# A decoder layer on one core: projecting k right behind q, ahead of the transposes of the attention weights

**Trace summary.** How to read it: one execution, slowest core, us unless ns; L and a number is a source line. 1 busy time by engine, 2 the same in 40 slices (tenths; PEclk the granted TensorE clock), 3 DMA queues, 4 the chain that set the end, 5 groups by cost and what they waited for, 6 DMA issues and landing times.

```text
span 623.0 us, 10498 instructions
## 1 busy us (share of the span) xinstructions
PE 573.4 (92%) x3592; PEld 500.4 (80%) x3592; DVE 430.4 (69%) x829; ACT 377.5 (61%) x882; POOL 429.8 (69%) x363
## 2 busy tenths in 40 slices
PE   6898898999999989989989896799999999999994
PEld 3758887988989879888878775578888888888884
DVE  3768989999889799898989978754243433333334
ACT  4599789968878686776896935274553232222323
POOL 5615856685788869974564897567897766667652
PEclk9899899999999999999999998999999999999998
DMA  6033255554676656566373665256544334433322
GB/s 242 1 116 97 72 142 125 137 127 117 173 137 145 157 142 146 152 135 147 82 215 94 137 151 132 84 156 173 151 148 103 112 111 118 111 107 107 108 55 67
DMA packets 40265, 78.40 MB, mean 126 GB/s; under 512 B 4532, under 2 KB 13116, under 8 KB 40092
## 3 DMA queue, kind: packets, MB, share of 16 engines
q1 hardware_dynamic: 34864, 60.11, 33.9%
q0 software_dynamic: 4736, 16.78, 14.1%
q10 hardware_dynamic: 620, 0.94, 0.7%
HBM read 58.94 MB, written 2.10 MB: 98 GB/s over the span
## 4 chain that ended last, share of the span: by engine, by line
PE 54%; DVE 19%; ACT 15%; issue 6%; POOL 3%; DMA 1%; SPq 0%; POOLq 0%; ACTq 0%; DVEq 0%
PE ring L1466 13%; PE ring L1467 12%; PE ring L1468 12%; DVE state L1161 5%; PE acc L1466 4%; PE acc L1468 4%; PE acc L1467 4%; ACT prob L795 2%; ACT prob L804 2%; DVE stage L1169 2%; ACT prob L793 2%; ACT prob L802 2%; DVE z_lo L1105 2%; DVE pT_lo L1105 2%; ACT q_hi L755 1%
## 5 line engine op out<-in xcount | busy, mean ns | idle before, releaser
L1387 DVE TENSOR_TENSOR over_v_hi<-over_pT_hi,ring 128x512 f32<-128x512 f32 x56 | 38.4, 685 | 111.4 <-PE ring L1468 100.4
L511 POOL TENSOR_TENSOR dbu<-dtu,bc 128x1024 f32<-128x1024 f32 x32 | 82.4, 2575 | 24.2 <-DVE state L1161 24.0
L1466 PE MATMUL ring<-xT_hi,wqk_hi 128*128 128x512 f32 x208 | 84.8, 407 | 6.9 <-DVE xT_lo L1090 2.8
L997 ACT ACTIVATE over_pT_hi<-ring 128x512 f32<-128x512 f32 x56 | 33.4, 598 | 90.4 <-PE ring L1468 87.1
L1467 PE MATMUL ring<-xT_lo,wqk_hi 128*128 128x512 f32 x208 | 82.6, 397 | 0.0
L1468 PE MATMUL ring<-xT_hi,wqk_lo 128*128 128x512 f32 x208 | 82.2, 395 | 0.0
L1161 DVE TENSOR_TENSOR_SCAN state<-da,dbu 128x1024 f32<-128x1024 f32 x31 | 77.8, 2511 | 1.0 <-ACT da L810 1.0
L1466 PE MATMUL ring<-xT_hi,over_u 128*128 128x512 f32 x144 | 57.9, 402 | 3.6 <-DVE v_lo L1105 1.7
L671 POOL TENSOR_TENSOR q_lo<-over_v_hi,q_hi 128x512 fp32r<-128x512 f32 x28 | 37.1, 1335 | 32.5 <-ACT q_hi L1004 32.5
L1400 DVE TENSOR_TENSOR over_v_hi<-over_v_hi,over_v_lo 128x512 f32<-128x512 f32 x54 | 46.6, 866 | 18.0 <-DMA over_v_lo<-w_blocks 10.4
L1169 DVE TENSOR_TENSOR stage<-state,bc 128x1024 f32<-128x1024 f32 x32 | 57.1, 1784 | 0.1
(11 more groups left out here) (224 smaller groups left out, 1987.4 us busy)
## 6 DMA issues: line engine op xcount, KB each, us to landing
bc<-bc_dram SPq DMA_DIRECT2D x64, 256.0 KB, 4.5
y<-stage POOLq DMA_DIRECT2D x31, 512.0 KB, 6.9
over_v_lo<-w_blocks SPq DMA_DIRECT2D x16, 512.0 KB
over_v_lo<-w_blocks SPq DMA_DIRECT2D x22, 256.0 KB
wqk_raw<-in_wqk SPq DMA_DIRECT2D x18, 256.0 KB, 3.9
wv_raw<-in_wf SPq DMA_DIRECT2D x14, 256.0 KB, 2.9
wqk_raw<-in_wf SPq DMA_DIRECT2D x14, 256.0 KB, 2.7
dt<-in_wf SPq DMA_DIRECT2D x12, 256.0 KB, 3.3
```

The costliest lines, as they stand in the source:

```text
L511: pool.tensor_tensor(dbu[:, s % 2, :].rearrange("p (m t) -> p m t", t=CH), dtu[:, :, half * CH:(half + 1) * CH], b_all[:, s, :].unsqueeze( ...
L997: act.activation(silu_g[:, s], bank(2 + 2 * c), ACT.Silu).then_inc(silu_d, 1)
L1387: dve.tensor_tensor(hid[:, s], silu_g[:, s], bank(3 + 2 * c), ALU.mult).then_inc(hid_d, 1)
L1466: pe.matmul(dst, lhs[0], rhs[0], start=start and n == 0, stop=False, skip_group_check=True)
```

**Starting point.**

- median of 3 runs: 623.31 us (622.76 to 625.23)
- profiled execution, its time and its span: 624.81 us, 623.0 us
- TensorE busy: 573.4 us, 92%
- VectorE busy: 430.4 us, 69%
- ScalarE busy: 377.5 us, 61%
- GpSimd busy: 429.8 us, 69%
- chain that ended last: TensorE 54%, VectorE 19%, ScalarE 15%

**Reference program.**

```python
q = jnp.einsum('bsd,hed->bhse', x, W_Q); k = ... W_K; v = ... W_V   # x: 4 x 256 x 256, 16 heads of 128
scores = jnp.einsum('bhse,bhme->bhsm', q, k) * scale
pattern = jax.nn.softmax(jnp.where(causal, -1e9, scores), axis=-1)
z = jnp.einsum('bhsm,bhme->bhse', pattern, v)
out = jnp.einsum('bhse,hde->bsd', z, W_O)
...
state = state * exp(d[..., None] * A) + (d * u)[..., None] * b[:, None, :]   # 256 steps, 16 states
y = jnp.einsum('bdn,bn->bd', state, c)
```

**Patch.** TensorE issues k's projection right behind q's, ahead of the output projection and the transposes. The ring's units are renumbered for that order (q 0-1, k 2-3, transposes 4-7, context 8-9), so a transpose now takes a bank that q or k left, and scores as before a bank of the transposes or the context. The context, now right behind the transposes, waits by name for the low parts of its two batches. ScalarE drains k ahead of the transposes, and the context ahead of the second `da`. VectorE drains k right behind q, and in odd heads (but the last) `times_c` moves ahead of the transposes' drains.

```diff
-Q_U, P_U, K_U, Z_U, S_U, V_U = 0, 2, 6, 8, 10, 28
+Q_U, K_U, P_U, Z_U, S_U, V_U = 0, 2, 4, 8, 10, 28
 # ScalarE, pair_act
                     if nxt:
                         for c in range(i, NC):
                             hi_qk(q_hi, gb + Q_U + c, base + Q_U + c, c, QSCALE)
+                    if nxt:
+                        for c in range(NC):
+                            hi_qk(k_hi, gb + K_U + c, base + K_U + c, c, 1.0)
...
                     for b in range(BATCH):
                         hi(pT_hi[:, b, :], gb + pt + b, base + pt + b + 1, cols=3 * P)
...
-                    if nxt:
-                        for c in range(NC):
-                            hi_qk(k_hi, gb + K_U + c, base + K_U + c, c, 1.0)
...
+                    for c in range(NC):
+                        hi_qk(z_hi, gb + z + c, base + z + c, c, 1.0)
                     if tail:
                         make_da(0, (j + 1) // STATES, (j + 1) % STATES, j + 1)
                     elif not first:
                         make_da(0, 0, j + 1, j + 1)
-                    for c in range(NC):
-                        hi_qk(z_hi, gb + z + c, base + z + c, c, 1.0)
 # VectorE, pair_dve
                         for c in range(NC):
                             lo_qk(q_lo, q_hi, gb + Q_U + c, hbase + c, c, QSCALE)
+                        for c in range(NC):
+                            lo_qk(k_lo, k_hi, gb + K_U + c, hbase + 2 + c, c)
+                    if i == 1 and not first and a != 15:
+                        times_c(0, j, loads)
                     for b in range(BATCH):
                         lo(pT_lo[:, b, :], pT_hi[:, b, :], gb + pt + b, hbase + hp + b + 1, cols=3 * P)
...
-                        times_c(0, j, loads)
+                            times_c(0, j, loads)
...
-                    if nxt:
-                        for c in range(NC):
-                            lo_qk(k_lo, k_hi, gb + K_U + c, hbase + 6 + c, c)
 # TensorE, pair_pe
                             proj(gb + Q_U + c, ahead[c], 0, c, c if half_next is None else half_next)
+                        for c in range(NC):
+                            if first and i == 0:
+                                pe.wait_ge(pre_read, 9 + c)
+                            pe.wait_ge(bank_read, before + K_U + c)
+                            proj(gb + K_U + c, ahead[c], 1, c, c if half_next is None else half_next)
                     if not (first and i == 0):
                         out_projection(prev, 1 if half_prev is None else half_prev, 1, tail and a == 13)
...
                         turn_probs(gb + pt + b, b)
...
-                    if nxt:
-                        for c in range(NC):
-                            pe.wait_ge(bank_read, before + K_U + c)
-                            proj(gb + K_U + c, ahead[c], 1, c, c if half_next is None else half_next)
                     for c in range(NC):
-                        pe.wait_ge(bank_read, before + z + c if nxt else before + pt + 2 * c + 5)
+                        pe.wait_ge(bank_read, before + z + 2 * c + 1 if nxt else before + pt + 2 * c + 5)
                         context(gb + z + c, i, c, half is not None)
```

More of the change, by code:

```diff
@@ L866, in pair_act @@
                     if last and i == 1:
-                        pt, z = P_U - 2, Z_U - 4
+                        pt, z = 0, 4
                     else:
@@ L1200, in pair_dve @@
                     nxt = not (last and i == 1)
-                    pt, z, hp, hz = (P_U, Z_U, 2, 8) if nxt else (P_U - 2, Z_U - 4, 0, 4)
+                    pt, z, hp, hz = (P_U, Z_U, 4, 8) if nxt else (0, 4, 0, 4)
                     if nxt:
@@ L1590, in pair_pe @@
                     nxt = not (last and i == 1)
-                    pt, z = (P_U, Z_U) if nxt else (P_U - 2, Z_U - 4)
+                    pt, z = (P_U, Z_U) if nxt else (0, 4)
                     here, half = slots_of(a, i) if tail else ((i, i), None)
@@ L1608, in pair_pe @@
                     for b in range(BATCH):
-                        if first and i == 0 and b < 2:
-                            pe.wait_ge(pre_read, 9 + b)
                         pe.wait_ge(bank_read, before + pt + b)
```

**Estimate beforehand.** TensorE was taken to set the attention's pace, so only its waits could change: 14 us new at the context, 1 for z_lo, 10 removed, +5, taken as +3. Predicted 626 us, range 616 to 634.

**Outcome.** Run time went up by 3.1%.

The changed kernel takes 644.42 us (median of 4 runs, 642.09 to 645.82) where the kernel before takes 624.27: the ratio is 1.031, with an interval from 1.0265 to 1.035. It is 20 us slower; the forecast was 626 us, at most 634. The profiled execution took 645.82 us, its span is 644.1 us against 623.0.

What follows compares the result with a forecast made beforehand.

Steps and rivals of the forecast that it cites:

- The new wait behind the transposes: Context waits for pT_lo about 0.6 us in each even head, 1.2 in odd ones; about 14 us over 15 heads.
- The waits that go: Transposes' waits for q's drain (8.9 us) and k's projection's waits for drained transposes (1.0 us) vanish: up to 10 us.
- The wait for z_lo: TensorE's wait for z_lo at the scores, 6.6 us, stays about as long or grows by a microsecond or so.
- the sum: Over the attention, 14 + 1 - 10 = +5 us at the full price, taken as +3 us.
- waits would hide in one another: In the attention, some new waits overlap, VectorE then standing closer to TensorE; +5 us is taken as +3.
- 1.8 us for `times_c`: In odd heads the moved product with C takes 1.8 us ahead of pT_lo, so context waits about 1.2 us.

**Why the prediction was wrong.**

- **The cause.** The change slowed the kernel from 624.3 to 644.4 us because VectorE's drains now come too late for TensorE. k's projection, about 2.8 us of TensorE's work, no longer stands between the transposes and the context, where it covered the drains of the transposes, and in odd heads `times_c` (the scan's product with C on VectorE) now stands ahead of these drains. TensorE waits in every head, and behind some of the longest waits it runs at half its clock. With `times_c` put back in its old place, and k alone moved, the kernel still took 641.0 us. With 1.6 us of other work of TensorE (the output projection) put behind the transposes as well, the eleven middle heads (from head 1's transposes to head 12's) took 226.5 us, as the 227.3 us before the change, against 235.9 without that cover and 241.1 in the changed kernel; the whole kernel took 633.1 us.
- **The new wait behind the transposes: right in sum.** The prediction had the context wait about 0.6 us in even heads and 1.2 in odd ones, 14 us in all over 15 heads (these terms sum to 13). Measured over these heads: 15.6 us, 0.4 to 0.7 in even heads, and 0.4 to 3.4 in odd ones, 1.6 on average.
- **The waits that go: right.** The transposes' wait for q's drain was to vanish; it went from 8.9 to 0.2 us. The 1.0 us that k's projection waited for drained transposes went too.
- **The wait for z_lo: too low.** It was to stay "about as long" or grow "by a microsecond or so"; over the attention it went from 6.6 to 9.8 us, 2.8 of them in head 14, where it was 0.5 before the change. The wait for v_lo, which the sum left out, went from 1.7 to 4.2 us.
- **The step that failed: the sum, which took +5 us of waits as the whole price and rounded it down to +3 because waits would hide in one another.** They did not hide: from head 0's transposes to head 15's TensorE's idle time grew from 22.1 to 31.0 us, by 8.9. The larger miss is a term that the sum hasn't got, the slower matmuls behind a long wait. In the eleven middle heads the same 1478 matmuls were busy 221.2 us instead of 211.6, at a mean granted clock of 0.94 instead of 0.99: 9.5 of the 13.8 us lost there. Behind context waits of 2.6 and 3.4 us the clock was 0.53 and 0.52 over the next 10.3 us, near the level of 1.2 GHz. When the pause of one such head was filled with matmuls that add zeros, its wait for pT_lo stayed (the context began 5.0 us after the transposes in either kernel), the clock stayed at 1.00, and context and scores took 5.77 us for 10.26: the low clock cost 4.5 us in that head. The Trainium skill, page "TensorE: Matmul & The Clock Gate", section "HAM oscillation — how this bites in real kernels", says that waits between groups of matmuls can send the clock back to half rate and that half the throttled time is then lost. The trace agrees: a mean clock of 0.53 over 10.26 us is, as an estimate, 9.6 us at the lower level (10.26 times 0.47 over 0.5), and half of that is 4.8 us beside the 4.5 measured.
- **Why two waits were that long.** The prediction took 1.8 us for `times_c`, its mean, and the same 1.2 us of wait in every odd head. The product took 1.2 to 3.4 us. It was 2.3 us in head 7 and 3.4 in head 11, where the context waited longest. In both it had begun behind an operation of GpSimd (`dbu`, begun 1.17 and 0.04 us earlier) and ended 1.1 us after it. An average over heads hid the two that mattered.
- **The part of times_c in it.** Moving `times_c` ahead of the drains in the kernel before, with k in its old place, took 640.0 us. So either half of the change costs 16 to 17 us by itself, and both 20: VectorE is late for TensorE in all three, and putting `times_c` back turned waits for pT_lo into waits for z_lo (5.7 to 11.8 us in the eleven heads). Put behind the scores instead, `times_c` took the kernel to 660.6 us, but there VectorE stood idle 19.2 us until stores of earlier products had landed, so that time says nothing of VectorE's room.
- **What stays open.** Moving k also came with ScalarE's context drain ahead of the second `da` and a later start of GpSimd on the output weights. Neither was undone by itself; the covered kernel keeps both and loses nothing in the eleven heads of its trace, so they aren't the cause there. The 7 us of the span outside those heads were read from the trace alone. What the clock cost over the whole kernel is read from the busy time of the same matmuls; the filling shows it in one head, and with the filling the kernel as a whole still took 642.8 us, as waits and low clock came up in another head.

**What to carry to other kernels.**

Before work of TensorE is moved away from behind a group of results, ask what it covers: whatever drains those results on ScalarE and VectorE needs that long, and the next user of them will wait for the difference. Price a wait of TensorE by its longest single instance as well as by its sum, and read the granted clock of the stretch behind it: in the eleven middle heads the added idle time cost 4 us and the slow clock 9. When two engines are both near 90% busy, as TensorE and VectorE are in this attention, moving a long operation of one away from one drain can put it ahead of another. And price an operation by its length in the place where it goes, not by its mean.

**What the runs showed of the hardware.**

A product of two operands on VectorE took from 1.2 to 3.4 us for the same shape, in the kernel before as in the changed one. The changed kernel's timeline: four of VectorE's instances, then GpSimd beside them.

```profile
87.27 1.23 DVE L1169 TENSOR_TENSOR stage<-state,bc 128x1024 f32<-128x1024 f32 x1
...
207.41 1.22 DVE L1169 TENSOR_TENSOR stage<-state,bc 128x1024 f32<-128x1024 f32 x1
...
212.71 3.16 DVE L1169 TENSOR_TENSOR stage<-state,bc 128x1024 f32<-128x1024 f32 x1
...
276.44 3.40 DVE L1169 TENSOR_TENSOR stage<-state,bc 128x1024 f32<-128x1024 f32 x1
```

```profile
87.39 3.38 POOL L511 TENSOR_TENSOR dbu<-dtu,bc 128x1024 f32<-128x1024 f32 x1 [2.83 <-DVE state L1161]
...
192.00 2.36 POOL L511 TENSOR_TENSOR dbu<-dtu,bc 128x1024 f32<-128x1024 f32 x1
...
209.20 0.88 POOL L519 DMA_DIRECT2D y<-stage  x1 [6.21 <-DVE stage L1169]
...
212.38 2.41 POOL L511 TENSOR_TENSOR dbu<-dtu,bc 128x1024 f32<-128x1024 f32 x1
...
276.40 2.35 POOL L511 TENSOR_TENSOR dbu<-dtu,bc 128x1024 f32<-128x1024 f32 x1
```

The one at 207.41 ran while GpSimd was idle. Those at 212.71 and 276.44 began after GpSimd's `dbu` and ended 1.1 us after it did. The same holds for all 18 products of this trace that began behind an operation of GpSimd with two operands: they ended 1.08 to 1.09 us after it, so that their length was set by how much of it was left, not by a fixed factor. The product at 87.27 began 0.12 us ahead of `dbu` and took 1.23 us; there `dbu` took 3.38 us instead of about 2.4. In these rows whichever of the two begins second pays. The Trainium skill, page "GPSIMD Engine Reference", section "1. Specifications", says that GpSimd shares its SBUF interfaces with VectorE and that VectorE's instructions with two SBUF inputs contend with it. These rows agree.

Not every long pause brought the clock down. With the output projection as cover and `times_c` ahead of the drains, the context of head 11 waited 2.3 us, and the stretch behind it ran at 1.00:

```profile
272.49:274.96 2.47, 0.16 (x2) 0.00 (x1) 2.47 (x4) 0.48 (x1) 0.85 (x2) 1.00 0.19 60
274.96:280.72 5.76, 5.76 (x50) 5.76 (x51) 5.76 (x16) 3.27 (x8) 4.32 (x4) 1.00 0.95 188
```

In the changed kernel, too, a wait of 1.65 us within head 4's scores was followed by the low clock (0.78 over the scores and the output projection behind them), and one of 1.71 us in head 2's was not (1.00). Its second longest wait, 2.90 us for v_lo in head 13, left the clock at 1.00; the shorter one of 2.58 us in head 7 did not.
